# Turning two feature-major inputs by transposing DMAs in place of PE transposes

### What does this kernel compute?

```
x: (16, 4096, 1024)
n1 = layernorm(x)
Bu = einsum('blh,pht->blpt', n1, B_mat)           # 1024 features -> 256 states x 2
ys = associative_scan over the sequence of a 2x2 linear recurrence per state, driven by Bu
y  = C_mat . ys (difference of the two parts) + n1 * D_vec
x  = x + layernorm(y)
n2 = layernorm(x)
h  = gelu(n2 @ binarize(w1).T + b1)               # 1024 -> 4096
f  = h @ binarize(w2).T + b2                      # 4096 -> 1024
out = x + layernorm(f)
```

### What was edited?

From the third unit of n1 and the second of n2 on, each tile of 128 x 1024 (bf16, 256 KB) is turned by one transposing DMA from n1tm or n2tm to n1fm or n2fm, SBUF to SBUF, issued from SP. The PE transposes and VectorE copies of these tiles are gone, the first two B groups stand four FFN2 blocks later, and n1's product with D on VectorE (dterm, in place in n1tm) waits for all four turns and stands behind the evacuation ev(u, 0).

```diff
--- before.py
+++ after.py
@@ -136,6 +136,8 @@
         d_xl = [sem(f"d_xl{r}") for r in range(2)]
         d_xs = [sem(f"d_xs{r}") for r in range(NSLOT)]
         d_st = [sem(f"d_st{r}") for r in range(NSLOT)]
+        d_t1 = sem("d_t1")
+        d_t3 = [sem(f"d_t3{r}") for r in range(2)]
 
         E_, V_, A_, G_ = Tally(), Tally(), Tally(), Tally()
 
@@ -193,6 +195,22 @@
                 k = (4 * u + m) % NSLOT
                 e.wait_ge(dve_done, V_["out", u, m])
                 e.dma_start(out=dram_tile(d_out, u, m), in_=slot(u, m)).then_inc(d_st[k], 16)
+
+            def turn1(w, i):
+
+                e.wait_ge(act_done, A_["ap", 1, w, i])
+                if i == 0:
+                    e.wait_ge(pe_done, E_["bu", w - 1, 3])
+                e.dma_start(out=n1fm.ap().rearrange("q (k j) -> q k j", k=8)[:, :, i * 128:(i + 1) * 128],
+                            in_=n1tm[:, i * H:(i + 1) * H], transpose=True).then_inc(d_t1, 16)
+
+            def turn3(v, m):
+
+                e.wait_ge(act_done, A_["ap", 2, v, m])
+                if m == 0:
+                    e.wait_ge(pe_done, E_["f1", v - 1, 31])
+                e.dma_start(out=n2fm.ap().rearrange("q (k j) -> q k j", k=8)[:, :, m * 128:(m + 1) * 128],
+                            in_=n2tm[m % 2][:, :], transpose=True).then_inc(d_t3[m % 2], 16)
 
             def load_w(j):
                 if j >= NSTAGE:
@@ -272,9 +290,19 @@
                     load_xl(w, 3)
                 for p in range(8, 11):
                     load_w1(8 * u + p)
+                for h in range(2):
+                    if w < NU:
+                        turn1(w, 2 * h)
+                        turn1(w, 2 * h + 1)
+                    if v < NU and h == 0:
+                        turn3(v, 0)
+                        turn3(v, 1)
+                if v < NU:
+                    turn3(v, 2)
                 store(u, 0)
                 if v < NU:
                     load_xs(v, 3)
+                    turn3(v, 3)
                 store(u, 1)
             store(NU - 1, 2)
             store(NU - 1, 3)
@@ -382,8 +410,10 @@
                 E_.at["t3", v, m] = E_.n
 
             def b_group(v, b):
-                if b == 0:
+                if b == 0 and v < 2:
                     e.wait_ge(dve_done, V_["n1fm", v, 3])
+                elif b == 0:
+                    e.wait_ge(d_t1, 64 * (v - 1))
                 if b >= 2:
                     e.wait_ge(dve_done, V_["u", v, b - 2])
                 elif v == 1:
@@ -426,8 +456,11 @@
                     e.wait_ge(dve_done, V_["u", u + 1, 2 + hb])
                 elif u >= 1:
                     e.wait_ge(act_done, A_["gelu", u - 1, 30 + hb])
-                if hb == 0:
+                if hb == 0 and u == 0:
                     e.wait_ge(dve_done, V_["n2fm", u, 3])
+                elif hb == 0:
+                    e.wait_ge(d_t3[0], 32 * u)
+                    e.wait_ge(d_t3[1], 32 * u)
                 w = w1r[g % 3]
                 for k in range(8):
                     mm = e.matmul(pb[hb % 2][:, :], w[:, k * 512 + hbq * 128:k * 512 + (hbq + 1) * 128],
@@ -540,25 +573,14 @@
                     for hb in range(32):
                         ffn2(u, m, hb)
                         if w < NU:
-                            if m == 0 and hb in (4, 10, 16, 22):
-                                t1(w, (4, 10, 16, 22).index(hb))
-                            if m == 1 and hb == 4:
+                            if m == 1 and hb == 8:
                                 b_group(w, 0)
-                            if m == 1 and hb == 16:
+                            if m == 1 and hb == 20:
                                 b_group(w, 1)
                             if m == 2 and hb == 4:
                                 b_group(w, 2)
                             if m == 2 and hb == 16:
                                 b_group(w, 3)
-                        if v < NU:
-                            if m == 1 and hb == 24:
-                                t3(v, 0)
-                            if m == 2 and hb == 10:
-                                t3(v, 1)
-                            if m == 2 and hb == 24:
-                                t3(v, 2)
-                            if m == 3 and hb == 8:
-                                t3(v, 3)
 
 
         def act_program(e):
@@ -590,7 +612,11 @@
                 apply(1, v, i, n1tm[:, i * H:(i + 1) * H], xl[(4 * v + i) % 2][:, :])
 
             def n2(v, m):
-                if m >= 2:
+                if m >= 2 and v >= 1:
+                    e.wait_ge(d_t3[m % 2], 32 * v - 16)
+                elif v >= 2:
+                    e.wait_ge(d_t3[m % 2], 32 * (v - 1))
+                elif m >= 2:
                     e.wait_ge(pe_done, E_["t3", v, m - 2])
                 elif v >= 1:
                     e.wait_ge(pe_done, E_["t3", v - 1, m + 2])
@@ -779,13 +805,14 @@
                 V_.at["n1fm", v, i] = V_.n
 
             def n2fm_in(v, m):
-                if m == 0 and v >= 1:
-                    e.wait_ge(pe_done, E_["f1", v - 1, 31])
                 evac(n2fm.ap().rearrange("q (k j) -> q k j", k=8)[:, :, m * 128:(m + 1) * 128])
                 V_.at["n2fm", v, m] = V_.n
 
             def dterm(v, i):
-                e.wait_ge(pe_done, E_["t1", v, i])
+                if v < 2:
+                    e.wait_ge(pe_done, E_["t1", v, i])
+                elif i == 0:
+                    e.wait_ge(d_t1, 64 * (v - 1))
                 e.tensor_tensor(n1tm[:, i * H:(i + 1) * H], drep[:, :], n1tm[:, i * H:(i + 1) * H], M).then_inc(dve_done, 1)
                 V_.did("dt", v, i)
 
@@ -1114,10 +1141,10 @@
                 if w < NU:
                     stats1(w, 2)
                     stats1(w, 3)
+                ev(u, 0)
+                if w < NU:
                     for i in range(4):
-                        n1fm_in(w, i)
                         dterm(w, i)
-                ev(u, 0)
                 if w < NU:
                     umul(w, 0)
                 out(u, 0)
@@ -1126,25 +1153,18 @@
                     tail(w, 0)
                 ev(u, 1)
                 if v < NU:
-                    n2fm_in(v, 0)
                     x1(v, 3)
                 if w < NU:
                     umul(w, 2)
                     tail(w, 1)
                 out(u, 1)
-                if v < NU:
-                    n2fm_in(v, 1)
                 if w < NU:
                     umul(w, 3)
                     tail(w, 2)
                 ev(u, 2)
-                if v < NU:
-                    n2fm_in(v, 2)
                 if w < NU:
                     tail(w, 3)
                     carry(w)
-                if v < NU:
-                    n2fm_in(v, 3)
             ev(NU - 1, 3)
             out(NU - 1, 2)
             out(NU - 1, 3)
```

### What does the profiler show before the change?

One profiled execution on the slowest core, in us unless ns is written; L12 is line 12 of the kernel. 1 busy time (PEld: TensorE's weight loads), 2 busy tenths in 40 slices (PEclk: granted clock), 3 DMA queues, 4 the chain that ended last, 5 costly groups with the idle time before them and its releaser, 6 DMA issues.

```text
span 2375.2 us, 32418 instructions; the slowest of 8 cores (2367.6 to 2375.2 us)
## 1 busy us (share of the span) xinstructions
PE 2134.9 (90%) x10698; PEld 1020.6 (43%) x10828; DVE 1402.7 (59%) x2163; ACT 822.3 (35%) x966; POOL 371.1 (16%) x776
## 2 busy tenths in 40 slices
PE   3234479999999999999999999999999999999997
PEld 1112334444444444444444444444444444444443
DVE  6976644757474755647474747566564747583303
ACT  2335943242515142332424151514233242415140
POOL 3020011121212021202112121202111121211100
PEclk9556579999999999999999999999999999999999
DMA  7314732221304141322222140413132211303010
GB/s 231 125 56 141 242 128 72 89 72 54 124 27 143 36 133 36 107 71 98 71 71 99 45 134 27 142 37 122 47 107 72 97 64 62 117 27 115 28 63 36
DMA packets 58148, 211.91 MB, mean 89 GB/s; under 512 B 6360, under 2 KB 6526, under 8 KB 57728
## 3 DMA queue, kind: packets, MB, share of 16 engines
q1 hardware_dynamic: 57984, 209.83, 26.7%
HBM read 172.06 MB, written 37.75 MB: 88 GB/s over the span
## 4 chain that ended last, share of the span: by engine, by line
PE 66%; DVE 18%; issue 10%; ACT 3%; DMA 1%; DVEq 1%; POOL 1%; SPq 0%; ACTq 0%; POOLq 0%
PE pb L433 37%; PE pc L451 21%; PE pc L411 4%; DVE u L811 3%; PE pb L394 2%; PE pt L361 2%; ACT gel L572 2%; DVE pool L878 2%; DVE pool L876 2%; DVE raw L761 1%; DVE u L826 1%; DVE raw L763 1%; DVE n2fm L734 1%; DVE u L805 1%; DVE xs L863 1%
## 5 line engine op out<-in xcount | busy, mean ns | idle before, releaser
L451 PE MATMUL pc<-w2r,gel 128*128 128x512 fp8e4 x4096 | 914.7, 379 | 0.0
L433 PE MATMUL pb<-n2fm,w1r 128*128 128x512 bf16 x4015 | 890.4, 379 | 25.2 <-DVE n2fm L734 21.5
L433 PEld LDWEIGHTS pb<-n2fm,w1r 128*128 128x128 fp8e4 x4096 | 400.1, 98 | 506.9 <-issue 27.7
L451 PEld LDWEIGHTS pc<-w2r,gel 128*128 128x128 bf16 x4096 | 396.0, 98 | 455.8
L609 ACT ACTIVATE gel<-pb,b1col,a1col 128x512 bf16<-128x512 f32 x512 | 396.5, 774 | 536.5 <-PE pb L433 536.5
L583 ACT ACTIVATE pool<-pool,rsn 128x1024 f32<-128x1024 f32 x128 | 157.9, 1234 | 762.6 <-POOL rsn L297 762.6
L292 POOL TENSOR_SCALAR te<-mv 128x1 f32<-128x1 f32 x256 | 74.7, 292 | 1901.9 <-DVE mv L767 1892.1
L295 POOL TENSOR_TENSOR rsn<-te,mhalf 128x1 f32<-128x1 f32 x256 | 188.7, 737 | 38.3 <-POOL te L292 0.6
L876 DVE TENSOR_TENSOR pool<-pc,a2rep 128x1024 f32<-128x1024 f32 x64 | 78.1, 1220 | 171.2 <-PE pc L451 171.2
L855 DVE TENSOR_TENSOR pool<-pc,n1tm 128x1024 f32<-128x1024 f32 x64 | 78.3, 1224 | 163.3 <-PE pc L411 162.9
L734 DVE COPY n1fm<-pt 128x1024 bf16<-128x1024 bf16 x64 | 44.0, 690 | 214.8 <-PE pt L361 214.8
(11 more groups left out here) (107 smaller groups left out, 1388.9 us busy)
## 6 DMA issues: line engine op xcount, KB each, us to landing
w1r<-scr_w SPq DMA_DIRECT2D x128, 512.0 KB, 3.3
xl<-x SPq DMA_DIRECT2D x64, 512.0 KB, 6.5
gel<-w SPq DMA_DIRECT2D x64, 512.0 KB, 4.9
xs<-x SPq DMA_DIRECT2D x64, 512.0 KB, 6.5
out<-xs SPq DMA_DIRECT2D x64, 512.0 KB, 2.9
scr_w<-w1r SPq DMA_DIRECT2D x8, 512.0 KB, 5.5
w2r<-B_mat SPq DMA_DIRECT2D x2, 1024.0 KB, 7.8
w2r<-C_mat SPq DMA_DIRECT2D x1, 2048.0 KB, 18.1
```

Of the source, the lines that this page charges most:

```text
L433: mm = e.matmul(pb[hb % 2][:, :], w[:, k * 512 + hbq * 128:k * 512 + (hbq + 1) * 128], n2fm[:, k * T:(k + 1) * T], start=(k == 0), stop=(k ...
L451: mm = e.matmul(pcm[m % 2][:, ng * 512:(ng + 1) * 512], gel[:, hb * T + m * 128:hb * T + (m + 1) * 128], w2r[:, hb * H + ng * 512:hb * H + ...
```

### How long did it take before?

| | |
|---|---|
| time, median of 3 (lowest to highest) | 2376.63 us (2376.51 to 2377.64) |
| the profiled execution: its time, span of its slowest core | 2376.71 us, 2375.2 us |
| busy share: PE, DVE, ACT, POOL | 90%, 59%, 35%, 16% |
| granted PE clock, mean of the slowest core | 0.949 |
| DMA | 211.91 MB, mean 89 GB/s |

### What happened to the run time?

Faster: a run takes 3.0% less time than it did.

| | before | after |
|---|---|---|
| time, median of 4 (lowest to highest) | 2376.57 us (2375.21 to 2377.64) | 2304.81 us (2303.05 to 2305.60) |
| span of the slowest core in the profiled execution | 2375.2 us | 2303.4 us |
| busy share of PE, DVE, ACT, POOL | 90%, 59%, 35%, 16% | 91%, 58%, 36%, 17% |
| DMA | 211.91 MB, mean 89 GB/s | 242.19 MB, mean 105 GB/s |

The ratio is 0.9697, 95% interval 0.9683 to 0.9712: 72 us, 3% less. In some executions of any of these kernels some cores, as a rule of one die, run at a lower granted clock and take longer; all times told here are of executions in which no core did, unless it is said.

The account below looks back on a forecast made before the run. The prediction took TensorE, almost without a gap at full clock, to bound the kernel: 2376.6 - 52 (transposes) - 21 (wait for VectorE's copy) = about 2304 us, plus 2 for small new waits: 2306 us, range 2298 to 2425.

Parts of the forecast that it names:

- the wait ahead of FFN1: First matmul of each unit, waiting for VectorE's last copy: 1.77 us in one unit, 21.5 us over the kernel, expected to go.
- The price of a group of transposes: On TensorE, eight PE transposes cost 0.45 us; 116 groups over the n1 and n2 turns give 52 us.
- six of them and a weight load: DMA queue before the Bu matmuls: six 256 KB turns and the load take some 13 us, within about 17 us.
- the prediction's bad case: DMA queue: at 3.3 us each the turns take about 23 us, and a 6 us stall takes back the gain.
- the other outcome: Slower, 0.31; strongest way: turns of 5 us or more, TensorE waiting 16 us in each of 14 units, about 2530 us.
- The forecast of 2 us for small new waits: Added to the sum of about 2304 us for small new waits, giving 2306 us.
- One premise: Steady state, TensorE: what it is spared or has to wait for in a unit moves the end by as much.

### Why was the prediction right?

The main cause of the 72 us (2376.6 to 2304.8) is TensorE's time. It bounds every unit, and the change took two things from it: the 116 groups of eight transposes, 0.446 us each, and the wait ahead of FFN1 for a VectorE copy. With the transposes put back as dead work into the changed kernel, all turns still on the DMA queue, it took 2355 us: 50 us are the transposes. With nothing but the last copy of n2 moved forward in VectorE's order, the kernel before took 2356.7 us (median of six) instead of 2376.1: 19 us are the wait. Together that is 70 of the 72 us. By the median span of the cores, which a single late core does not move, it is 51.6 and 20.0 of 72.4 us; what is left was not traced.

- The price of a group of transposes was read from starts, 0.45 us, and not from the length of its row, 0.61 us (that the group "ends" after 0.45 us is loosely said: the next matmul starts then). The units confirm it: 124.32 us with no group, 126.10 with four (only n2 turned by DMAs), 127.89 with eight. At 0.61 us the transposes alone would have filled the whole gain, 71 us, and the wait would have been worth nothing. The Trainium skill, "TensorE: Matmul & The Clock Gate", section "Wait — 56ns, not 53.3ns?", gives 55.6 ns from start to start for 128 columns and 215.7 ns for 512 at the full clock. The traces agree (0.446 us / 8 = 55.8 ns; 124.32 us / 576 = 215.8 ns).
- The wait ahead of FFN1 was said to go because n2's last turn would be ready 15 us ahead. In one unit of the changed kernel that turn was issued at 1049.11 and took 3 to 5 us, and FFN1 started at 1067.33: 13 to 15 us to spare. The size was put a little high: 21 us by the page, 19 by experiment. On the profiled core the first FFN1 matmul of each unit has no record, and its 0.2 us read as idle time; on the cores with every record the waits add up to 18.5 us.
- The turns were said to be in time because six of them and a weight load take some 13 us of the 17 that TensorE needs up to the B matmuls. They take 12 of 17.7, but not in the way of that sum, and here luck helped. The sum gave each turn 1.65 us, half of what a plain transfer of 512 KB takes to land, one after the other, and the load 3.3 us. In fact a turn lands 3.2 to 3.8 us (medians) after its issue, as late as the plain transfer. Taken one after the other at that they would need over 20 us, the prediction's bad case. They overlap: what counts is the 1.3 us from one issue to the next, and one landing at the end. No row of the kernel before showed either number; the prediction left the other outcome 31%.
- The changed kernel waits for none of the turns. With the first B group brought from 17.7 to 9.1 us behind the start of FFN2, TensorE stood 2.1 to 3.3 us for the turns in every unit, 38 us in all, and the time was 2354 us. So the margin is real, and it is 5 to 6.5 us (17.7 less 9.1 and the wait). Spread over six turns it would be used up, by estimate, at some 2.3 us from issue to issue in place of 1.3.
- The forecast of 2 us for small new waits was not needed: in a unit of the changed kernel TensorE is busy for 124.32 of 124.32 us.
- One premise was too simple: that whatever TensorE is spared moves the end by as much. With n1 alone turned by DMAs the transposes saved 25 us and the time fell by only 9. The B groups, placed later for the turns, pushed VectorE's last copy back (the wait grew from 1.2 to 1.6 us a unit to 1.9 to 2.3), and in 4 of 13 units the granted clock fell behind the longer wait and cost 1.7 us more each. With the copy moved forward as well that kernel took 2337.5 us, 19 us less than the kernel before with the copy forward. With n2 alone turned by DMAs the time fell by 48 us, with both by 72: the two halves together gain 15 us more than the sum of each alone, because n2's turns take away the copy that is pushed back when n1 alone is turned.

Relief of VectorE as such paid next to nothing: it has 5.3 us less work in a unit (79.5 to 74.2), but only the one copy at the end of its order was waited for. The kernel with all copies still made and that one moved forward took 2356.7 us; with all the copies gone and the transposes still done, 2354.8 us.

### What carries over to other kernels?

Price work on a saturated TensorE by the starts of its neighbours, not by row lengths, and look for a small wait at the seam of each unit separately: here a quarter of what the DMA turns gained (19 of 72 us) could be had by moving one copy forward. A transposing DMA is a good trade when its input is ready early: add up the turns that stand in one queue ahead of the first use (1.3 us each and about 4 us for the last to land), and put the first use behind that sum, as far as TensorE has other work to do until then. When half of a change is tried alone, see which engine's order ends the unit next, or its gain is taken for too small.

### What did the runs show of the hardware?

- A wait of 2 us on TensorE can cost more than itself. Behind waits of 2.0 to 2.3 us (n1 alone by DMAs) the granted clock over the next 4 us was 0.57 to 0.59 in some units, that is mostly at its lower level (1.2 GHz), and 1.00 in others behind an equal wait; each fall cost 1.7 us. Over the eight cores of that execution the clock fell behind 29 of 112 waits. In the kernel before, with waits of 1.2 to 1.6 us (read as up to 1.8 us on two cores), it fell behind none of 112.
- A transposing DMA of 256 KB within SBUF (128 x 1024, bf16) keeps SP for 1.22 us and lands 3.2 to 3.8 us after its issue (medians of the changed kernel). Of one that ran with hardly anything beside it, the profile shows, over 3.2 us from its issue in 40 slices of 0.08 us (busy tenths of the 16 engines; GB/s; packets):

```profile
DMA  0000000000000026999999999999999900000001
GB/s 0 0 0 0 0 0 0 0 0 0 0 0 0 0 64 144 205 227 211 218 211 218 182 224 192 198 205 387 211 164 87 29 6 0 0 0 0 0 0 10
DMA packets 1021, 0.27 MB, mean 85 GB/s; under 512 B 1020, under 2 KB 1020, under 8 KB 1020
```

  So it moves in about a thousand packets, each under 512 B. They start 1.1 us after the issue and keep the engines 90% busy or more for 1.3 us, at mostly 180 to 230 GB/s. That is as long as the 1.3 us between the issues of turns in a row, and SP's 1.22 us is about as long too; which of the two sets the pace was not separated. The Trainium skill, "DMA: Bandwidth & Descriptors", section "Latency and other measured facts", has 261 GB/s for a transposing DMA with a non-contiguous middle dimension, by which a turn would take an estimated 1.0 us. The measurement decides here, and is slower.
